# Splitting each fp32 transposition into two 64-row matmuls in an embedding-interaction kernel

### What is the reference?

```python
e = jnp.stack([tbl_f[ids[:, f]] for f in range(40)], axis=1)       # 1024 x 40 x 64
i_idx, j_idx = np.triu_indices(40, k=1)                            # 780 pairs
viW = jnp.einsum('bpd,pde->bpe', e[:, i_idx], L0_rec_W)
z = jnp.einsum('bpe,bpe->bp', viW, e[:, j_idx])
h = jnp.concatenate([z, dense_ctx], axis=1)                        # 1024 x 796
h = jnp.maximum(h @ W_top1 + b_top1, 0.0)                          # 512
h = jnp.maximum(h @ W_top2 + b_top2, 0.0)                          # 256
y = h @ W_top3
```

### What does the change do?

Each group of transpositions becomes two steps of the tensor engine: "transpose" does the upper 64 rows (64 samples) of each tile and counts up `x_begun`; "lows" waits for it and does the lower 64 rows, into the other 64 columns of the same bank, and counts up `x_transposed`. The rehearsal may put other work between the two, and takes both to be in the array mode of the units. In the half of the samples that the third pass works, a third block of eight partners is done as "rows" at stage 19, so fields 16 to 23 of that pass are gathered into the part of `emb` that the second pass has left, not into `staged`. SCALAR_PAIRS, FEW, GATHER_SLACK, PACE, the quotas (with a set of their own from stage 10 of the last pass), and how many and how late the last row units are, have other values.

```diff
--- before.py
+++ after.py
@@ -18,30 +18,33 @@
 TURN_SLOTS = 3
 SUM_BANKS = 1
 PRODUCT_SLOTS = 15
-SCALAR_PAIRS = 4
+SCALAR_PAIRS = 8
 W_COLUMNS = 5120
 W_LOADS = 8
 STAGED_TILES = 24
 X_STACKS = 16
 FIELD_TILES = 6
 GROUP = 32
-BLOCKS_FROM = ((4, 14), (4, 8))
-FEW = 2
+BLOCKS_FROM = ((4, 14), (4, 8, 19))
+FEW = 1
 RUN = 7
 
 UNITS_AHEAD = 2
 X_AHEAD = 5
 LOADS_AHEAD = 3
-LAST_BY_VECTOR = 3
-LAST_ROWS_BY = 0.4
+LATE_STAGE = 10
+LAST_BY_VECTOR = 6
+LAST_ROWS_BY = 0.6
+TOPS = 70
 LAG = 10
 MLP_PACE = 0.6
-GATHER_SLACK = 9000
-PACE = 1.1
-
-QUOTA = ({"scalar": 0.86, "gpsimd": 0.00, "vector": 0.14},
+GATHER_SLACK = 6000
+PACE = 1.4
+
+QUOTA = ({"scalar": 0.82, "gpsimd": 0.04, "vector": 0.14},
          {"scalar": 0.72, "gpsimd": 0.28, "vector": 0.00},
-         {"scalar": 0.70, "gpsimd": 0.30, "vector": 0.00})
+         {"scalar": 0.66, "gpsimd": 0.30, "vector": 0.04},
+         {"scalar": 0.68, "gpsimd": 0.32, "vector": 0.00})
 BACKLOG = {"scalar": 22937, "gpsimd": 6112, "vector": 9662}
 HALVE_TWICE = 0.4
 
@@ -165,7 +168,7 @@
         self.loaded = [s for s, (_, k) in enumerate(self.stages) if width_of(k, D)]
         self.load_at, self.load_after = self.rings([width_of(self.stages[s][1], D) for s in self.loaded],
                                                         W_COLUMNS, 2)
-        self.staged = [s for s, (_, k) in enumerate(self.stages) if 2 * k >= 16]
+        self.staged = [s for s, (_, k) in enumerate(self.stages) if 2 * k >= self.kept(self.stages[s][0])]
         self.staged_at, self.staged_after = self.rings([self.tiles_of(self.stages[s][0]) for s in self.staged],
                                                        STAGED_TILES, 1)
         self.groups = []
@@ -235,6 +238,17 @@
         p, k = self.stages[self.loaded[n]]
         return k - LOADS_AHEAD if p == 0 and k > LOADS_AHEAD else None
 
+    def kept(self, p):
+
+
+        layout = self.layout(p)
+        return layout.width * len(layout.blocks_from)
+
+    def third_ends(self):
+
+
+        return self.of_stage[(len(PASSES) - 1) * (self.F // 2) - 1][-1]
+
     def half_of(self, p):
         return PASSES[p][0] // self.NB
 
@@ -323,7 +337,7 @@
         busy = {e: 0.0 for e in self.ENGINES}
         busy["gpsimd"] = 3500.0
         work = {"scalar": 0.0, "gpsimd": 0.0}
-        todo = {k: 0 for k in ("load", "x_copy", "transpose", "unit", "product", "mlp", "evac")}
+        todo = {k: 0 for k in ("load", "x_copy", "transpose", "lows", "unit", "product", "mlp", "evac")}
         gathers = [(p, f, t) for p in range(len(PASSES)) for f in range(F) for t in range(*PASSES[p])]
         sums = {"scalar": [], "tensor": [], "gpsimd": []}
         finishes, outs = [], []
@@ -389,10 +403,12 @@
         def gather_ok():
             p, f, _ = gathers[0]
             s = p * (F // 2) + f // 2
+            if 16 <= f < self.kept(p):
+                return have(("product", self.third_ends()))
             if f < 16:
                 return self.field_ends(p) is None or have(("product", self.field_ends(p)))
             j = self.staged_after[self.staged.index(s)]
-            return j is None or have(("transpose", self.group_of[self.staged[j]]))
+            return j is None or have(("lows", self.group_of[self.staged[j]]))
 
         def gpsimd():
             if gathers and gather_ok():
@@ -412,7 +428,7 @@
 
         def scalar():
             s = todo["x_copy"]
-            if s < len(self.groups) and have(("transpose", s)):
+            if s < len(self.groups) and have(("lows", s)):
                 p, k0, k1 = self.groups[s]
                 return ("x_copy", s), 0.83 * (k1 - k0) * self.tiles_of(p) * P + 160, None
             n = todo["evac"]
@@ -466,8 +482,12 @@
                     self.region_ends(s) is None or have(("product", self.region_ends(s))))
 
             def transpose():
-                return run("full", ("transpose", s), 107 * (k1 - k0) * self.tiles_of(p), 200)
-            if can_transpose and (early <= 1 or mode[0] == "full"):
+                return run("rows", ("transpose", s), TOPS * (k1 - k0) * self.tiles_of(p), 200)
+            low = todo["lows"]
+            if low < s and have(("transpose", low)):
+                p, k0, k1 = self.groups[low]
+                return run("rows", ("lows", low), TOPS * (k1 - k0) * self.tiles_of(p), 200)
+            if can_transpose and (early <= 1 or mode[0] == "rows"):
                 return transpose()
             u = todo["unit"]
             unit_ok = u < len(units) and turn_free() and have(("x_copy", self.group_of[self.stage_of[u]]),
@@ -538,7 +558,7 @@
             unit = units[u]
             if unit.kind != "rows":
                 return "tensor"
-            quota = QUOTA[unit.p]
+            quota = QUOTA[unit.p + (unit.p == len(PASSES) - 1 and unit.k >= LATE_STAGE)]
             queued = {"scalar": busy["scalar"] - now + work["scalar"],
                       "gpsimd": max(busy["gpsimd"] - now, 0) + work["gpsimd"],
                       "vector": sum(finish_cost(f) for f in finishes if units[f].how == "vector")}
@@ -570,7 +590,7 @@
                 self.order[e].append(step)
                 kind, n = step[:2]
                 if e == "tensor":
-                    mode[0] = {"unit": "rows", "sum": "cols"}.get(kind, "full")
+                    mode[0] = {"unit": "rows", "transpose": "rows", "lows": "rows", "sum": "cols"}.get(kind, "full")
                 if kind in todo:
                     todo[kind] += 1
                 if kind == "unit" or (kind == "mlp" and n >= self.late_tasks):
@@ -676,6 +696,7 @@
         first_loaded = sem("first_loaded")
         gathered = [[sem(f"gathered{p}_{k}") for k in range(F // 2)] for p in range(len(PASSES))]
         w_loaded = [sem(f"w_loaded{s}") for s in range(W_LOADS)]
+        x_begun = sem("x_begun")
         x_transposed = sem("x_transposed")
         x_copied = sem("x_copied")
         u_ready = sem("u_ready")
@@ -747,10 +768,19 @@
 
             return tile % FIELD_TILES
 
+        def block_of(p, b, tile):
+
+
+            if b < FIELDS // 8:
+                return emb[:, field_of(tile), b * BANK:(b + 1) * BANK]
+            t = tile - PASSES[p][0]
+            return emb[:, field_of(PASSES[1][0]) + t // 2, t % 2 * BANK:(t % 2 + 1) * BANK]
+
         def gathered_into(p, k, tile):
 
-            if 2 * k < FIELDS:
-                return emb[:, field_of(tile), 2 * k * D:2 * (k + 1) * D]
+            if 2 * k < plan.kept(p):
+                b, at = divmod(2 * k * D, BANK)
+                return block_of(p, b, tile)[:, at:at + 2 * D]
             return staged[:, plan.staged_at[plan.staged.index(p * (F // 2) + k)] + tile - PASSES[p][0], :]
 
         def xt_of(p, k0, k1):
@@ -819,7 +849,10 @@
                     if f == 0 and n == 1 and t == PASSES[1][0]:
                         pool.wait_ge(idx_rest_loaded, 16)
                     if f % 2 == 0 and t == PASSES[n][0]:
-                        if f >= FIELDS:
+                        if FIELDS <= f < plan.kept(n):
+                            if f == FIELDS:
+                                pool.wait_ge(prod_ready, plan.third_ends() + 1)
+                        elif f >= FIELDS:
                             j = plan.staged_after[plan.staged.index(s)]
                             if j is not None:
                                 pool.wait_ge(x_transposed, plan.group_of[plan.staged[j]] + 1)
@@ -914,7 +947,7 @@
                     if unit.kind == "rows":
                         u_in = acc("unit", n)[:, :, :]
                         v = product_of(n).rearrange("p (g c) -> p g c", g=2)
-                        e = emb[:, field_of(unit.tile), unit.b * BANK:(unit.b + 1) * BANK]
+                        e = block_of(p, unit.b, unit.tile)
                         e = e.unsqueeze(1).broadcast_to([P, 2, BANK])
                     elif unit.kind == "own":
                         u_in = acc("unit", n)[:, :, 0:wide]
@@ -1003,9 +1036,20 @@
                         pe.wait_ge(gathered[p][k], 32 * tiles)
                         for t in range(tiles):
                             at = ((k - k0) * tiles + t) * P
-                            last = pe.matmul(acc(kind, n)[:, 0, at:at + P],
-                                             gathered_into(p, k, PASSES[p][0] + t), ident[:, :],
-                                             start=(at == 0), stop=(at == (k1 - k0) * tiles * P - P), is_transpose=True)
+                            last = pe.matmul(acc(kind, n)[:, 0, at:at + D], gathered_into(p, k, PASSES[p][0] + t)[0:D, :],
+                                             ident[0:D, 0:D], start=True, stop=True, is_transpose=True)
+                    last.then_inc(x_begun, 1)
+                elif kind == "lows":
+
+                    p, k0, k1 = plan.groups[n]
+                    tiles = plan.tiles_of(p)
+                    pe.wait_ge(x_begun, n + 1)
+                    for k in range(k0, k1):
+                        for t in range(tiles):
```

(4 more changed lines are left out.)

### What does the profiler show before the change?

How to read it: one execution, slowest core, us unless ns; L and a number is a source line. 1 busy time by engine, 2 the same in 40 slices (tenths; PEclk the granted TensorE clock), 3 DMA queues, 4 the chain that set the end, 5 groups by cost and what they waited for, 6 DMA issues and landing times.

```text
span 616.7 us, 13794 instructions
## 1 busy us (share of the span) xinstructions
PE 588.9 (95%) x3748; PEld 288.6 (47%) x3748; DVE 500.0 (81%) x498; ACT 556.0 (90%) x4386; POOL 414.1 (67%) x434
## 2 busy tenths in 40 slices
PE   0779999999999999999999999998999999999998
PEld 0335555565556655655346434533343333333346
DVE  0368989999999899999884789986899999997721
ACT  1079999999999999999989999997899999999953
POOL 6777777777787788878787799886788861221000
PEclk9989999999999999999999999998999999999999
DMA  3342444338542444431522101225023302200000
GB/s 73 99 133 70 130 148 153 115 109 273 181 117 72 136 154 120 143 117 34 177 59 68 24 12 61 68 74 198 13 83 89 95 15 79 86 2 2 1 1 1
DMA packets 22719, 55.24 MB, mean 90 GB/s; under 512 B 7761, under 2 KB 9169, under 8 KB 20722
## 3 DMA queue, kind: packets, MB, share of 16 engines
q1 hardware_dynamic: 12402, 43.86, 21.4%
q0 software_dynamic: 10240, 10.51, 8.5%
HBM read 54.33 MB, written 0.00 MB: 88 GB/s over the span
## 4 chain that ended last, share of the span: by engine, by line
PE 77%; POOL 16%; issue 3%; DMA 2%; DVE 0%; ACT 0%; DVEq 0%; ACTq 0%
PE uacc L1034 25%; PE uacc L1024 23%; PE zacc L1047 15%; POOL prod L840 6%; POOL staged L829 6%; PE side L1072 4%; POOL emb L829 4%; PE side L1006 3%; PE uacc L1028 3%; PE uacc L1072 1%; PE uacc L1077 1%; DMA staged<-in_tbl,idx 1%; PE side L1077 1%; PE side L1063 1%; DMA emb<-in_tbl,idx 0%
## 5 line engine op out<-in xcount | busy, mean ns | idle before, releaser
L860 ACT ACTIVATE prod<-prod 128x64 f32<-128x64 f32 x2144 | 512.5, 248 | 2.6 <-DVE prod L929 2.6
L860 ACT ACTIVATION_READ_ACCUMULATOR prod<-prod 128x1 f32 x2144 | 418.0, 195 | 0.0
L929 DVE TENSOR_TENSOR prod<-uacc,xt 128x1024 f32<-128x1024 f32 (+1 forms) x220 | 243.1, 1120 | 49.4 <-PE uacc L1034 45.7
L929 DVE TENSOR_TENSOR prod<-uacc,emb 128x1024 f32<-128x1024 f32 x200 | 240.4, 1217 | 29.7 <-PE uacc L1024 28.7
L829 POOL DMA_INDIRECT staged<-in_tbl,idx x192 | 181.8, 947 | 52.8 <-issue 48.3
L1024 PE MATMUL uacc<-w_sb,xt 64*128 64x512 f32 x800 | 208.2, 610 | 1.3 <-ACT xt L851 0.9
L1034 PE MATMUL uacc<-xt,w_sb 64*128 64x256 f32 (+1 forms) x1128 | 193.0, 456 | 1.5 <-ACT xt L851 1.4
L829 POOL DMA_INDIRECT emb<-in_tbl,idx x128 | 121.1, 946 | 39.9 <-issue 36.3
L840 POOL TENSOR_TENSOR prod<-prod 128x512 f32<-128x512 f32 (+1 forms) x110 | 111.0, 1011 | 54.5 <-DVE prod L929 49.5
L1034 PEld LDWEIGHTS uacc<-xt,w_sb 64*128 64x128 f32 x1128 | 103.6, 189 | 80.5 <-issue 47.4
L1047 PE MATMUL zacc<-prod,pick 128*32 128x256 f32 (+1 forms) x1248 | 113.9, 447 | 1.8 <-DVE prod L929 1.8
(11 more groups left out here) (34 smaller groups left out, 92.7 us busy)
## 6 DMA issues: line engine op xcount, KB each, us to landing
w_sb<-in_weights SPq DMA_DIRECT2D x6, 1152.0 KB, 5.5
w_sb<-in_weights SPq DMA_DIRECT2D x6, 1024.0 KB, 4.9
w_sb<-in_weights SPq DMA_DIRECT2D x6, 896.0 KB, 5.0
w_sb<-in_weights SPq DMA_DIRECT2D x6, 768.0 KB, 4.3
w_sb<-in_weights SPq DMA_DIRECT2D x6, 640.0 KB, 4.1
w_sb<-in_weights SPq DMA_DIRECT2D x3, 1280.0 KB, 5.4
w_sb<-in_w SPq DMA_DIRECT2D x2, 1792.0 KB, 10.0
w_sb<-in_weights SPq DMA_DIRECT2D x6, 512.0 KB, 7.4
```

Of the source, the lines that this page charges most:

```text
L860: last = act.activation(pv[:, j * D:(j + 1) * D], pv[:, j * D:(j + 1) * D], ACT.Copy, accum_out=zv[:, j:j + 1])
L929: dve.tensor_tensor(v, u_in, e, ALU.mult).then_inc(prod_ready, 1)
```

### How fast was the old version?

| | before |
|---|---|
| median of 3 runs | 616.11 us (615.77 to 617.57) |
| profiled execution, and its span | 618.68 us, 616.7 us |
| TensorE busy (weight loads apart: 288.6) | 588.9 us, 95% |
| ScalarE busy | 556.0 us, 90% |
| VectorE busy | 500.0 us, 81% |
| GpSimd busy | 414.1 us, 67% |
| mean granted TensorE clock | 0.992 |
| TensorE's share of the chain that ended last | 77% |
| TensorE's longest waits, in total | 17.8 us for the gathers into `emb`, 2.3 us for a gather into `staged` |

### What was predicted before the run?

The prediction took TensorE to bound the kernel, with ScalarE close behind. Gains of 5 us from the split transpositions, 1 us from the third block and 1 us from the new order gave 616 - 7 = 609 us, range 601 to 618.

### What happened to the run time?

The kernel now needs 0.67% more time.

The changed kernel took 621.34 us (median of 5 runs, 619.66 to 621.88), the kernel before 617.24 us beside it (5 runs): ratio 1.0067, 95% interval 1.0052 to 1.0081. The profiled execution is the fastest of the five (619.66 us, span 617.7 us, mean granted clock 0.997); that of before was one of its slower ones (618.68 us, clock 0.992), so the two spans lie closer than the medians. The other four runs of the changed kernel took 620.81 to 621.88 us at mean granted clocks of 0.989 to 0.994: its profile shows it at its best.

What follows compares the result with a forecast made beforehand.

Steps and rivals of the forecast that it cites:

- TensorE bounds the kernel: Between 130 and 240 us TensorE is busy 109.69 of 110 us, with idle time only at start and end.
- ScalarE is close behind, so the gain pays only as long as the sums keep up: Between 130 and 240 us ScalarE is busy 109.53 us, so time won on TensorE pays only while sums keep up.
- The price of a half: Transpositions on TensorE: 64-row halves at 70 to 100 ns each, against at most 10 us of switches saved; net 5 us gained.
- The prediction's way to the slower side: 64-row transpositions limited by weight loads at 125 ns, 40 us instead of 23, tail waiting for row sums: 622 us; slower 0.18.
- 1 us more from the new order: Whole kernel: the re-made order of work was put at a further gain of 1 us.
- the third block: Last stage: four field units become row units, TensorE drops about 2 us of column sums; net 1 us gained.

### Why was the prediction wrong?

**Main cause.** Splitting the transpositions made them about 11 us cheaper for TensorE, and the order of work that the rehearsal built around them cost more than that. It did so in two ways. The first is short runs of column sums: TensorE was allowed to sum a single unit's products, and a single unit of the third pass takes 0.98 us where two take 0.99. With that permission alone added to a kernel that had only the split, the time went from 619.6 to 629.0 us. The second is that transpositions were placed right behind their gathers, so TensorE ran into GpSimd's stream. A kernel with only the split, sums mostly in pairs, was 3.5 us slower than the kernel before; with its transpositions kept 8 us behind the gathers it was 3.7 us faster (613.76 us, ratio 0.9937).

In the changed kernel one remedy alone gave nothing: with sums in pairs again but the transpositions still so early it stayed at 621.4 us, as waits and half-clock stretches took the place of the short runs. With both remedies it took 613.15 us, ratio 0.9929 to the kernel before, where the change as made had 1.0067. The late transpositions without the pairs were not run on the changed kernel, so how its loss divides between the two is read from its trace: there the short runs are much the larger part.

**"TensorE bounds the kernel"** stands for the kernel before, as far as it was tried: with ScalarE's sums cut to half their columns (58 us less work) it took 617.85 us against 617.65. The reading beside it, that the page shows idle time only at the start and the end, was wrong. TensorE stood for 2.35 us at 424.5 us, waiting for a gather, and ran at half clock for 6.8 us behind it. That wait was the sign of the stream that the prediction left out. **"ScalarE is close behind, so the gain pays only as long as the sums keep up"** failed. ScalarE's 109.53 busy us of 110 were no limit; 15 buffers of products stand before it, and it can fall behind. What TensorE had behind it was the gathers: in an unbroken row GpSimd issues one every 1.25 us (298.80, 300.05 us and on, in the kernel with only the split).

**The price of a half.** The prediction took 0.1 us for each switch of the array's mode and 70 to 100 ns for a half, and expected 5 us net; at its own 90 ns, 4 of the 10 us would be left. The switch was right, the half too dear: a group of four fell from 0.79 to about 0.54 us (medians of the stretches that hold one, less their units), 0.25 us over the 43 groups behind 45 us, 11 us. The halves' weight loads last 138 ns against 141 for whole ones, but they overlap the matmuls on the other rows, so eight halves pass in about 0.51 us. The Trainium skill, "TensorE: Matmul & The Clock Gate", section "LDWEIGHTS (loading the stationary operand)", says that a load's time depends on its columns and not on its rows; the trace agrees, with 138 and 141 ns. The prediction's way to the slower side, weight loads that hold the halves at 125 ns, gave 622 us (616 + 7 is 623, before its slower tail), near the measured 621.3, for a reason that did not occur: that nearness is luck.

**"1 us more from the new order"** is the step that failed. It took the re-made order for a small gain, and it was a loss of some 17 us: the kernel is 4.1 us slower although the transpositions gave 11 us and the third block about 2. Two lines of the diff made it. `FEW = 1` raised the runs of sums in the third pass from 33 to 45 and the odd ones from 14 to 24. From 45 to 588 us sums took 110.2 us for 206 units where 211 took 102.3, about 10 us more than their number explains. All passes together had 106 runs there instead of 79, and each slows the unit on either side by about 0.10 us, which is 5 us more: some 15 of the 17 together. The rehearsal prices a sum by its columns and a switch of mode, not by how much of the array it fills, and so promised 610.3 us, against 614.9 for the kernel before. The Trainium skill, "TensorE: Matmul & The Clock Gate", section "Part 3: Packing small matmuls — row/col tiling", describes tiles of the array that work at the same time; the trace agrees, 0.98 us for one unit's two column groups and 0.99 for all four.

The other line is `if can_transpose and (early <= 1 or mode[0] == "rows")`. Before, the clause asked for "full", a mode that TensorE is rarely in, so transpositions waited until nearly needed. "rows" is its mode most of the time, so a group is transposed as soon as the rehearsal has its gather landed, and the time between gather and transposition fell from a median of 10.7 to 4.1 us. The real TensorE runs up to 6 us ahead of the rehearsal, and GpSimd does not. In the kernel with the split alone that lead was lost in one wait of 4.83 us near 300 us and at the half clock behind it, and it took 619.6 us; told to keep 8 us behind the gathers it took 613.8. In the profiled run of the changed kernel this second way shows little, 1.98 and 1.61 us of waits and no half clock behind them; its other runs had lower mean clocks, and their waits were not recorded.

**What stays open.** In the two best variants 3.7 and 4.3 us of the 11 arrived. In the first of them the sums still took 108.2 us, in 86 runs, against 102.3 in 79. Where the rest of the saving went in the second, whose sums took 101.3 us, no run shows.

**The third block** was put at 1 us net of gain; taken out of the changed kernel, the ratio went from 1.0067 to 1.0100, so it is worth about 2 us, twice what was forecast.

**Direction and chances.** 609 us in a range of 601 to 618 missed 621.3, and the direction had 0.70 on faster and 0.18 on slower. The sum added up what the matmuls save and gave the order of the rest, which the same diff re-made, one microsecond.

### What carries over to other kernels?

When a static order is made from cost estimates, a change of the costs changes the order, and its worth has to be read in the new order: count runs, switches and the distance between a producer's finish and the consumer's step. A busy share of 99% does not show a bound where the engine has a deep buffer before it; cutting its work in place, with the order kept, is a cheap test. Nor does a share of the chain that ended last: here the fastest variant had 35% on TensorE and a slow one 80%. Matmuls that fill part of the array's columns belong in pairs, and an in-order engine should take data some microseconds after a fixed-pace producer has landed it, not at once.

### What did the runs show of the hardware?

TensorE's clock fell to its lower level behind short waits in mid-kernel. After idle times of 2.35 us (kernel before, at 424.5 us), 2.22 us at the same place (the kernel before with its ScalarE sums cut), 4.83 and 4.91 us (the split alone, and the split with single units' sums allowed), and 2.32, 2.32 and 2.87 us (the changed kernel with sums in pairs) the records show 0.5 of full clock, 1.2 GHz, for 3.4 or 6.8 us each; after 1.98 and 1.61 us (the changed kernel) and once after 2.20 us (the changed kernel with its first eight groups transposed whole) they show none. Each stretch costs half its length, 1.7 or 3.4 us, so such a wait of 2.3 us costs 4 to 6. In the kernel before:

```profile
415.00:423.00 8.00, 8.00 (x40) 4.11 (x38) 6.59 (x9) 8.00 (x69) 6.72 (x8) 1.00 0.38 111
427.00:433.00 6.00, 6.00 (x16) 2.76 (x18) 2.45 (x2) 5.01 (x39) 1.68 (x2) 0.50 0.28 101
```

These are its windows ahead of that wait and behind it, with the granted clock third from the end: 40 matmul records started in 8 us there, 16 in 6 us here. Each change between full-array, row-half and column-group matmuls costs about 0.10 us (0.96 instead of 0.86 us for the unit beside it). The Trainium skill, "TensorEngine Tiling (Array Packing)", section "Key Properties", says that changing the tiling mode drains the engine; the 0.10 us agree with it.
